# The first norm's fourth batch inside the first banded step, and GpSimd adding six tiles at the end of a decoder layer

### What is the reference?

```python
x = x + banded_attention(layernorm(x), w_qkv, w_out)    # 16 heads of 64; a query sees 64 keys
x = x + cross_attention(layernorm(x), ctx, ctx)         # 16 heads of 16, softmax over 512 keys
xf = layernorm(x)
probs = softmax(xf @ w_router)                          # 8 experts
gates = top2(probs) / sum(top2(probs))                  # cw: the gates at the chosen experts
y = (silu(xf @ w1[e]) * (xf @ w3[e])) @ w2[e]           # hidden 512
out = sum over e of cw[:, e] * y[e] + (silu(xf @ sw1) * (xf @ sw3)) @ sw2
x = x + out
```

### What does the change do?

The fourth batch's norm leaves the opening. VectorE does it in the first step, behind the second maxima; GpSimd takes the inverse root with one power, for which it fills `minus_half` earlier; TensorE turns the rows at that step's end, and ScalarE copies them as its last work of the step. TensorE waits for that copy in the second step, ahead of turning the probabilities. The banks of the opening's transposes become (0, 1, 0, 1, 2, 3, 2, 3), and GpSimd's constants wait for twelve normalised tiles and not for sixteen. ScalarE's `copy_vs(0, 0)` comes ahead of the third batch's copies.

A second shared piece of the last batch goes ahead of the experts' loop, and two are left behind it. GpSimd adds the rows of the first three loads (six tiles) with six additions, VectorE those of the other five with ten.

```diff
-SHARED_PIECES = 1
+SHARED_PIECES = 2
+BY_POOL = 3
...
-            if n == 0:
+            if n == 0 and t0 < NT - QT:
                 dve.wait_ge(std_ready, k)
                 nc.vector.reciprocal(...)
...
+        FIRST_BANK = (0, 1, 0, 1, 2, 3, 2, 3)
...
             for b in range(B - 1):
-                sp.wait_ge(combined, 2 * (b + 1))
+                sp.wait_ge(pool_combined, min(BY_POOL, 2 * (b + 1)))
+                if 2 * (b + 1) > BY_POOL:
+                    sp.wait_ge(combined, 2 * (b + 1) - BY_POOL)
                 sp.dma_start(y_out[b], xs[:, QT * b:QT * (b + 1), :])
... gpsimd
-            pool.wait_ge(xn_ready, NT)
+            nc.gpsimd.memset(minus_half[:], -0.5).then_inc(halves_ready, 1)
+            pool.wait_ge(xn_ready, NT - QT)
...
+            pool.wait_ge(halves_ready, 1)
+            inverse_roots(NT - QT, NT, B)
             pool.wait_ge(c_loaded, 16)
             pool.wait_ge(cross_consts_ready, 1)
             values(0)
...
+            pool.wait_ge(e_added, 2 * SHARED_FIRST)
+            for k in range(BY_POOL):
+                two = xs[:, 2 * k:2 * k + 2, :]
+                pool.wait_ge(y_loaded[k], 16)
+                nc.gpsimd.tensor_tensor(two, two, y_choice[:, k, 0, :, :], ALU.add).then_inc(pool_combined0, 1)
+                pool.wait_ge(pool_combined0, k + 1)
+                nc.gpsimd.tensor_tensor(two, two, y_choice[:, k, 1, :, :], ALU.add).then_inc(pool_combined, 1)
... scalar
-            for b in range(B):
+            for b in range(B - 1):
                 ln_scalar(act, QT * b, QT * (b + 1), b + 1)
...
-            copy_xnT(B - 1)
             copy_vs(0, 0)
+            copy_xnT(2)
... scalar, pair_step
                 if st.more:
                     copy_vs(n + 1, 1 - st.par)
+                if st.first and st.b == 0:
+                    copy_xnT(B - 1)
... vector, pair_step
                 maxima(n, par, 1)
+                if st.first and st.b == 0:
+                    rows1(B - 1)
                 inverse_sums(n, par, 0)
... vector, behind the loop
             dve.wait_ge(e_added, 2 * SHARED_FIRST)
-            hidden(SHARED_FIRST, range(SHARED_PIECES, 2))
-            combine_halves(0, 1)
-            hidden(SHARED_FIRST, range(2, 3))
-            combine_halves(1, 3)
-            hidden(SHARED_FIRST, range(3, 4))
-            combine_halves(3, 2 * B)
-            dve.wait_ge(combined, 2 * B)
+            hidden(SHARED_FIRST, range(SHARED_PIECES, FC))
+            combine_halves(BY_POOL, 2 * B)
+            dve.wait_ge(combined, 2 * B - BY_POOL)
             add_shared(B - 1)
... tensor
             turn_rows1(2)
-            turn_rows1(3)
-            pe.wait_ge(xnT_ready, B * DC)
+            pe.wait_ge(xnT_ready, 2 * DC)
... tensor, pair_step
                 if st.prior:
+                    if st.first and st.b == 1:
+                        pe.wait_ge(xnT_ready, B * DC)
...
                 if st.first:
                     turn_context(DC * st.b + 1)
+                    if st.b == 0:
+                        turn_rows1(B - 1)
... tensor, ahead of the experts' loop
             turn_rows(1, 1, 1, 7)
+            shared_hidden(3, range(1, SHARED_PIECES))
             shared_out(2, range(1, 2))
```

More of the change, by code:

```diff
@@ L156, in decoder_layer @@
         yg = region_a[:, 0:TOP * NT * D].rearrange("p (n d) -> p n d", d=D)
+        y_choice = yg.rearrange("p (k t i) d -> p k i t d", k=2 * B, i=TOP)
         gs = gt
@@ L248, in decoder_layer @@
         combined0, combined = sem("combined0"), sem("combined")
+        pool_combined0, pool_combined = sem("pool_combined0"), sem("pool_combined")
         x_in = x.rearrange("b (t p) d -> b p t d", p=P)
@@ L537, in _ @@
             nc.gpsimd.memset(mask[0:W, 0, 0:W], MASKED).then_inc(masks_ready, 1)
-            pool.wait_ge(xn_ready, NT)
+            nc.gpsimd.memset(minus_half[:], -0.5).then_inc(halves_ready, 1)
+            pool.wait_ge(xn_ready, NT - QT)
             pool.wait_ge(ident_ready, 1)
             nc.gpsimd.tensor_copy(ident_b[:], ident[:]).then_inc(masks_ready, 1)
-            nc.gpsimd.memset(minus_half[:], -0.5).then_inc(halves_ready, 1)
             nc.gpsimd.memset(ones_b[:], 1.0).then_inc(ones_filled, 1)
@@ L567, in values, with inverse_roots @@
                     nc.gpsimd.tensor_copy(vp[:, t, :, 0:XD], src[:, t]).then_inc(vp_ready, 1)
+            def inverse_roots(t0, t1, k):
+                pool.wait_ge(var_ready, k)
+                nc.gpsimd.tensor_tensor(rstd[:, t0:t1], rstd[:, t0:t1], minus_half[:, t0:t1], ALU.pow).then_inc(rstd_ready, 1)
+            pool.wait_ge(halves_ready, 1)
+            inverse_roots(NT - QT, NT, B)
             pool.wait_ge(c_loaded, 16)
@@ L578, in normalise @@
                     nc.gpsimd.tensor_tensor(cur, cur, inv, ALU.mult).then_inc(probs_ready, 1)
-            def inverse_roots(t0, t1, k):
-                pool.wait_ge(var_ready, k)
-                nc.gpsimd.tensor_tensor(rstd[:, t0:t1], rstd[:, t0:t1], minus_half[:, t0:t1], ALU.pow).then_inc(rstd_ready, 1)
             def split_context(m):
@@ L622, in _ @@
                 normalise(LAST + k, k)
-                if k == 3:
-                    pool.wait_ge(halves_ready, 1)
                 if k in (3, 6, 9):
@@ L679, in copy_xnT @@
                     act.wait_ge(turned, n + 1)
-                    nc.scalar.activation(xnT[:, c, b * S:(b + 1) * S], ps[:, n % 4, :], ACT.Copy).then_inc(xnT_ready, 1)
+                    nc.scalar.activation(xnT[:, c, b * S:(b + 1) * S], ps[:, FIRST_BANK[n], :], ACT.Copy).then_inc(xnT_ready, 1)
             def copy_xqT(m, bank):
@@ L879, in add_y, with rows1 @@
                 nc.vector.tensor_tensor(tiles, tiles, ps[:, bank or (QB, KB)[i], :], ALU.add).then_inc(x1_ready, 1)
-            for b in range(B):
+            def rows1(b):
                 dve.wait_ge(x_loaded[b], 16)
@@ L884, in _ @@
                 ln_rows(dve, 0, QT * b, QT * (b + 1), b + 1)
+            for b in range(B - 1):
+                rows1(b)
                 if b == 2:
@@ L1125, in _ @@
             for b in range(SHARED_FIRST):
-                hidden(b + 1, range(1))
+                hidden(b + 1, range(1 if b < SHARED_FIRST - 1 else SHARED_PIECES))
                 add_shared(b)
@@ L1141, in _ @@
             copy_hidT(MT - 1, (MT - 1) % 2)
-            y_choice = yg.rearrange("p (k t i) d -> p k i t d", k=2 * B, i=TOP)
             def combine(k, i):
@@ L1150, in combine @@
                 else:
-                    dve.wait_ge(combined0, k + 1)
+                    dve.wait_ge(combined0, k + 1 - BY_POOL)
                 nc.vector.tensor_tensor(two, two, y_choice[:, k, i, :, :], ALU.add).then_inc((combined0, combined)[i], 1)
@@ L1176, in turn_rows1 @@
                     pe.wait_ge(xn_ready, QT * (b + 1))
-                    if n >= 4:
-                        pe.wait_ge(xnT_ready, n - 3)
-                    turn(pe, xn, b, c, n % 4, turned)
+                    if b % 2:
+                        pe.wait_ge(xnT_ready, n - 1)
+                    turn(pe, xn, b, c, FIRST_BANK[n], turned)
             def turn_context(m):
```

### Where does the old version spend its time?

One profiled execution on the slowest core, in us unless ns is written; L12 is line 12 of the kernel. 1 busy time (PEld: TensorE's weight loads), 2 busy tenths in 40 slices (PEclk: granted clock), 3 DMA queues, 4 the chain that ended last, 5 costly groups with the idle time before them and its releaser, 6 DMA issues.

```text
span 915.5 us, 17815 instructions
## 1 busy us (share of the span) xinstructions
PE 881.8 (96%) x6270; PEld 520.5 (57%) x6271; DVE 525.3 (57%) x929; ACT 413.4 (45%) x1097; POOL 213.6 (23%) x257
## 2 busy tenths in 40 slices
PE   5999999999999998999999999999999999999997
PEld 3676777667777665333333333465566666666664
DVE  6556666666667888687888898652222222222225
ACT  2755544555445445576777778511122222222220
POOL 1644511122115244012000000047211111111110
PEclk9999999999999999999999999999999999999999
DMA  8931120000002210225333421632311111111107
GB/s 252 230 85 43 53 75 19 21 6 17 8 1 53 53 36 19 76 59 151 92 97 102 115 59 49 220 126 98 72 35 46 46 46 43 39 44 46 46 24 281
DMA packets 71461, 68.23 MB, mean 75 GB/s; under 512 B 15986, under 2 KB 62482, under 8 KB 71410
## 3 DMA queue, kind: packets, MB, share of 16 engines
q1 hardware_dynamic: 68002, 58.20, 22.8%
q0 software_dynamic: 3408, 9.34, 2.9%
HBM read 44.48 MB, written 22.88 MB: 74 GB/s over the span
## 4 chain that ended last, share of the span: by engine, by line
PE 87%; DVE 8%; ACT 1%; issue 1%; DMA 1%; SPq 1%; POOL 1%; ACTq 0%; DVEq 0%; POOLq 0%
PE ps L1632 15%; PE ps L1646 7%; PE ps L1323 6%; PE ps L1309 6%; PE ps L1215 6%; PE ps L1199 6%; PE ps L1562 6%; PE ps L1268 6%; PE ps L1206 5%; PE ps L1291 5%; PE ps L1256 3%; PE ps L1234 3%; PE ps L1243 3%; PE ps L1593 3%; DVE xnm L895 2%; PE ps L1638 2%
## 5 line engine op out<-in xcount | busy, mean ns | idle before, releaser
L895 DVE TENSOR_REDUCE xnm<-ps 128x2 f32<-128x1024 f32 x128 | 153.8, 1220 | 31.4 <-PE ps L1291 31.0
L768 ACT ACTIVATE region_b<-ps 128x512 f32<-128x512 f32 x256 | 146.7, 594 | 51.1 <-PE ps L1309 47.9
L1632 PE MATMUL ps<-region_a,xn 128*128 x312 | 143.9, 604 | 0.1
L693 ACT ACTIVATE region_a<-ps,nmax 128x128 f32<-128x128 f32 x256 | 90.5, 366 | 83.2 <-DVE nmax L862 83.2
L578 POOL TENSOR_TENSOR region_a<-region_a,rinv 128x512 f32<-128x512 f32 x64 | 66.5, 1040 | 196.9 <-DVE rinv L868 196.9
L1133 DVE TENSOR_TENSOR region_b<-region_b,ps 128x512 f32<-128x512 f32 x39 | 26.8, 688 | 137.9 <-ACT region_b L828 137.9
L1309 PE MATMUL ps<-region_b 98*128 98x512 bf16 x256 | 96.7, 387 | 3.4 <-DMA region_b<-xmT 1.9
L1632 PEld LDWEIGHTS ps<-region_a,xn 128*128 128x128 f32 x312 | 56.3, 190 | 61.2 <-issue 58.7
L671 POOL DMA_INDIRECT ydst<-xn,dest x39 | 37.8, 970 | 207.6 <-ACT xn L834 207.6
L828 ACT ACTIVATE region_b<-ps 128x512 f32<-128x512 f32 x39 | 23.3, 597 | 136.1 <-PE ps L1632 136.1
L1323 PE MATMUL ps<-region_b 128*32 128x256 f32 x1024 | 82.0, 393 | 0.0
(11 more groups left out here) (145 smaller groups left out, 1189.3 us busy)
## 6 DMA issues: line engine op xcount, KB each, us to landing
region_a<-in_L_ffn_w_dram SPq DMA_DIRECT2D x16, 512.0 KB, 3.6
region_b<-scr_k SPq DMA_DIRECT2D x96, 64.0 KB, 2.6
xsort<-zrow SPq DMA_DIRECT2D x1, 4992.0 KB, 21.6
xn<-xsort SPq DMA_DIRECT2D x39, 128.0 KB, 2.0
region_b<-in_L_ffn_w_dram SPq DMA_DIRECT2D x8, 512.0 KB, 8.0
region_a<-ydst SPq DMA_DIRECT2D x8, 512.0 KB, 7.2
region_a<-in_L_attn_w_qkv_dram SPq DMA_DIRECT2D x16, 192.0 KB, 2.9
scr_k<-region_a SPq DMA_DIRECT2D x24, 128.0 KB
```

What stands on the lines that cost most here:

```text
L768: nc.scalar.activation(ex[:, k % 2, h, :], ps[:, 4 + u % 2, :], ACT.Exp).then_inc(ex_ready, 1)
L895: nc.vector.tensor_reduce(xnm[:, par, h, 2 * q2:2 * q2 + 2], ps[:, bank:bank + 2, :], AXX, ALU.max, negate=True).then_inc(nmax_ready, 1)
L1632: mm = nc.tensor.matmul(ps[:, bank, :], xgT[:, par, c, :], we[:, c, :], start=(c == 0), stop=(c == DC - 1))
```

### How long did it take before?

| what | value |
|---|---|
| time of the profiled execution, its span | 917.25 us, 915.5 us |
| TensorE's matmuls, busy | 881.8 us (96%) |
| VectorE, ScalarE, GpSimd, busy | 525.3, 413.4, 213.6 us |
| mean granted TensorE clock | 0.998 of full speed |
| fourth batch on VectorE, statistics to rows | 17.96 to 21.84 us |
| ScalarE's copies `copy_vs(0, 0)` | 0.64 and 0.52 us |
| ScalarE's two copies of a batch to `xnT` | 1.06 to 1.09 us |
| VectorE's first free moment in the first step | 27.72 us, behind the second maxima |
| TensorE idle before the last shared products (L1593), their time | 2.50 us, 7.14 us |

### Faster or slower?

Slower: a run takes 0.52% more time than it did.

The kernel takes 924.78 us after the change (median of 20 runs, 921.54 to 928.31). The kernel before takes 920.57 us (20 runs, 914.92 to 925.18, the three that the prediction started from among them); the median of those three, 918.06 us, lay 2.5 us lower. The ratio is 1.0052, with a 95% interval of 1.0038 to 1.0067: slower by 0.52%, or 0.0052 x 920.57 = 4.8 us. The forecast was 919.3 us, up to 923.5.

The account below looks back on a forecast made before the run. TensorE was taken to set the time nearly everywhere, with loads and VectorE binding the end. 918.06 + 0.6 (start) + 1.0 (end) = 919.6 us; 919.3 us was stated, range 914.5 to 923.5.

Parts of the forecast that it names:

- the size of the piece: Ahead of the experts' loop: the moved shared piece, four of 24 matmuls, delays loop end and loads by 1.74 us.
- the price of VectorE's additions: Behind the loop: three additions of 0.62 us and two of 0.69 follow the last load, ending near 914.1 us.
- the last load's landing: Behind the loop: the last load of the experts' rows lands 13.6 us after the first issue, at 910.8 us.
- TensorE's own end: Behind the loop: TensorE's last product ends near 909.4 us, where it ended at 912.2.
- The first scores: Opening: scores begin once batch three is copied, at 22.95 us, 0.8 us earlier than 23.72.
- The second scores: Second step: they come near 32 us, not 31.05, after waiting for the fourth norm; 0.3 to 1 us lost.
- The base: Whole kernel: 918.06 us taken as the time before the change, to which the forecast added its losses.

Follow-up runs that it names:

- The change's end alone: Against the kernel before: second shared piece ahead of the loop, six additions on GpSimd, hidden values first, opening unchanged; 927.78 us, ratio 1.0054.
- the start alone: Against the kernel before: only the fourth batch's move into the first step, with its root, banks, copies and waits; 923.38 us, ratio 0.9991.
- the piece alone: Against the kernel before: second shared piece ahead of the loop, hidden values first, all sixteen additions on VectorE, opening unchanged; 925.93 us, ratio 1.0021.
- GpSimd's additions alone: Against the kernel before: GpSimd adds the first three loads' rows, hidden values first, one shared piece ahead of the loop, opening unchanged; 922.61 us, ratio 0.9992.

### Why the forecast of little change was wrong

"The old end" is here the part behind the experts' loop as the kernel before has it: VectorE makes hidden values and additions in turn. In "the new end" it makes all hidden values first; four of the five kernels measured with it also have more of the shared expert's work ahead of the loop.

The main cause. The kernel became slower because a second piece of the shared expert's products runs ahead of the experts' loop. It takes TensorE 3.44 us there with no gap to fill, so the loop ends that much later, and with it the loads of the experts' rows, which follow 3.4 us behind it. Behind the loop the loads and VectorE's additions set the end, and what TensorE no longer has to do there is worth less: 3.44 us of its work fewer, with the new order, made that stretch 23.0 us where three traces of the old end have 24.6 in the mean, and another 3.4 us fewer made it no shorter (24.2). A second cause is GpSimd: with its additions the stretch is 24.6 and not 23.0 us. From the first turning of sorted rows to the end the kernel takes 267.2 us, where three traces of the old end have 262.7, 264.2 and 264.3, so 3.5 us more than their mean of 263.7. The change's end alone made the kernel 5.0 us slower (3.2 to 6.8; 2.8 us among executions with the same mean granted clock of 0.993), the start alone changed nothing measurable (ratio 0.9991, 0.9972 to 1.0010), and with GpSimd idle one more piece ahead of the loop made it 1.9 us slower (0.3 to 3.5), two more 5.0 us (2.7 to 7.2). GpSimd's additions without the piece changed nothing measurable (ratio 0.9992, 0.9974 to 1.0010); on top of the piece the times put them at some 3 us (5.0 - 1.9) or, among executions at 0.993, at 1.2 us (927.1 less 925.9), the traces at 1.6. The whole change measures 4.8 us.

The sizes by the traces: 3.4 us for the piece, 1.6 us for GpSimd, less 1.6 us that the end gives back, 3.5 us in all. No run has the new order of VectorE's work alone, so what of the 1.6 us given back is the order and what TensorE's shorter work isn't shown.

Point by point:

- The forecast said that the piece moved ahead delays the loads by its whole length, and that the loads and VectorE bind the end. That was right; the size of the piece was the failed term. The forecast divided the 10.46 us of the late products by six, as four of 24 matmuls; but the 24 are three pieces, eight records each, so a piece is 10.46 / 3 = 3.49 us and not 1.74. The trace shows 3.44 us. This alone is 1.7 us of the sum.
- The second failed term is the price of VectorE's additions. The forecast put the last load's landing 13.6 us behind the first issue and VectorE's end 16.9 us behind it (914.1 - 897.2), at 0.62 us for each addition. The landing held with GpSimd adding too (13.9 us in the kernel after, the last issue at 906.6 us plus 10.3). The end held only while GpSimd was idle: with the piece alone 923.09 + 1.29 - 907.46 = 16.9 us, with GpSimd adding as well 920.13 + 1.28 - 903.03 = 18.4 us. VectorE's first three additions beside GpSimd's took 1.01, 1.33 and 1.75 us. So handing six additions to GpSimd costs 1.5 us at the end and relieves VectorE only of work that it did while it waited for loads: it idled 3.50 us instead.
- TensorE's own end was forecast 2.8 us earlier (909.4 for 912.2), as if its whole gap of 2.50 us before the last products went. From the first late product it came 1.0 us earlier once the moved 3.44 us are set off: the gap stayed at 1.46 us. The kernel after doesn't wait for it, so this cost nothing.
- The first scores were expected at 22.95 us, behind the third batch's copies. They began at 20.17 us: the new wait counts four copies, those of the first two batches, and the forecast read six. The second scores were expected near 32 us, behind a fourth norm from 26.9 us that takes 4.2 us, and came at 30.09: VectorE began the norm at 24.09 us, and it took 4.9 us, 1.05 of them GpSimd's root. The kernel lost what it had won by the wait of 1.50 us before the fourth batch's transposes, which the forecast had, and by a wait of 1.36 us for their copies in the second step, which it had not. What is left, 1.0 us lost from one like event to the next (26.1 us against 25.1, in both traces with the new start), is the upper end of the 0.3 to 1 us that was expected, by luck: the forecast had that loss at the second scores, where the kernel led by 1.0 us.
- The base. The sum was put on 918.06 us, the median of three runs; twenty gave 920.57. Of the miss of 924.78 - 919.3 = 5.5 us that is 2.5 us. The range had to hold it and did not. The forecast's own sum was 919.6 us, and 919.3 was then stated; the difference has no reason given.
- Another possible cause was that the new start lowers TensorE's clock in the middle, as the stretch from the third step's scores to the first turning of sorted rows was 3.7 us longer in the profiled execution (614.3 us, before 610.6). It fell: four kernels with the old start and the new end have 613.8 to 619.0 us there, a second trace of the kernel before 609.6, and the new start alone 614.1. The start isn't needed for it, and with the start alone neither the time nor the clock moved (0.988 to 0.998, as before), so it is taken for the spread of single executions.

A part of the loss was given back in a way that the forecast's sum didn't have. In the old end TensorE stood 2.5 to 2.7 us before the last products, and in two of three traces it then ran them at a mean granted clock of 0.81, in 8.8 us and not 7.14, with VectorE waiting for it. In all five traces with the new end the gap is 1.45 to 1.53 us, since VectorE's hidden values no longer stand behind additions, and the products took 7.14 us at 1.00. This fits the piece alone costing 1.9 us and not the 3.0 us that comes out against the trace that the forecast read, and GpSimd's additions alone being not slower although their stretch behind the loop is 1.2 us longer than in that trace; the intervals of the times are too wide to show it. How often the old end falls into the low clock is known from three traces only, so the split of the 4.8 us stays open to about 1 us. An estimate of what the sum lacked: 2.5 us of base, 1.7 of the piece, 1.5 of GpSimd and 0.4 of the start on the 919.6 us make 925.7 us, 0.9 more than measured, which is of the size of what was given back.

### What carries over to other kernels?

Work moved ahead of a loop is neutral for the engine that does it, but not for what starts when the loop ends: here the loads and the additions on their rows were the longer chain, so each piece moved ahead delayed the end, and behind the loop TensorE would have done it beside the loads. Before a helper engine takes over additions, look at what the engine it relieves does in that time; here it waited for loads, and the additions it still had to do became slower beside the helper's.

### What did the runs show of the hardware?

- An fp32 matmul with 512 columns leaves two records of 128x512 in the trace (a shared piece is four such calls in the code and shows x8), and takes 3.44 / 4 = 0.86 us in a full stream.
- VectorE's addition of two SBUF tiles (128x512, fp32) starts every 0.62 us alone, and took 1.01 to 1.75 us beside the same addition on GpSimd, whose own rose from 1.27 to 1.59 and 1.71 us. The Trainium skill (GPSIMD Engine Reference, Specifications) says that GpSimd shares its SBUF interfaces with VectorE and that they contend when VectorE's instruction has two SBUF inputs; by that rule, the traces agree.
- TensorE's granted clock fell in some executions behind gaps, and the time of one and the same kernel went with it: the kernel before, in the first 33 runs beside the experiments, took 920.5 to 922.2 us at a mean granted clock of 0.996 to 0.998, and 925.7 to 927.5 us at 0.988 to 0.990. The Trainium skill (TensorE: Matmul & The Clock Gate, What's actually happening) says that the engine's clock is gated by how busy it was before; the trace of the kernel before with 2.67 us of idle TensorE ahead of the last products agrees, with a granted clock of 0.50 (1.2 GHz) from 906 to 908 us, behind that gap, and 1.00 (2.4 GHz) from 909 us on, while 1.00 throughout behind the gap of 2.50 us shows that a gap does not always bring it.
